# Local attention in strips of 32 queries by 64 keys, with the carried keys written by ScalarE

**Trace summary.** One profiled execution on the slowest core, in us unless ns is written; L12 is line 12 of the kernel. 1 busy time (PEld: TensorE's weight loads), 2 busy tenths in 40 slices (PEclk: granted clock), 3 DMA queues, 4 the chain that ended last, 5 costly groups with the idle time before them and its releaser, 6 DMA issues. The chain is left out here.

```text
span 5065.6 us, 141545 instructions
## 1 busy us (share of the span) xinstructions
PE 4828.9 (95%) x46192; PEld 3060.8 (60%) x46192; DVE 3798.8 (75%) x8349; ACT 3584.9 (71%) x10731; POOL 3573.6 (71%) x4474
## 2 busy tenths in 40 slices
PE   7999999999999998799999997999999999999997
PEld 4666666666666665344444444666666666666664
DVE  5888888788888786276666636888878788788885
ACT  4888888888888886123333335888888888888885
POOL 6988888888889885221222108888888888888884
PEclk8999999999999998599999988999999999999998
DMA  2122121221212211100000002122122221222211
GB/s 76 47 57 54 44 62 49 55 56 43 62 48 54 56 45 32 20 1 5 3 3 3 3 1 75 45 58 53 46 61 49 56 54 44 61 50 56 54 43 33
DMA packets 296784, 217.40 MB, mean 43 GB/s; under 512 B 81996, under 2 KB 293576, under 8 KB 295112
## 3 DMA queue, kind: packets, MB, share of 16 engines
q1 hardware_dynamic: 296008, 207.74, 16.3%
HBM read 40.83 MB, written 1.05 MB: 8 GB/s over the span
## 5 line engine op out<-in xcount | busy, mean ns | idle before, releaser
L541 POOL TENSOR_TENSOR inv<-ssm,neg_half 128x8 f32<-128x8 f32 x768 | 1365.4, 1778 | 118.5 <-DVE ssm L860 55.0
L555 POOL TENSOR_TENSOR rot<-t 128x256 f32<-128x256 f32 x1536 | 1123.3, 751 | 331.9 <-DVE t L849 263.2
L732 ACT ACTIVATE prob<-ps,nmx,inv 128x96 f32<-128x96 f32 x3072 | 1288.2, 434 | 55.0 <-DVE nmx L846 43.3
L628 PE MATMUL ps<-w_qkv,xs 128*128 128x512 f32 x1536 | 874.5, 652 | 58.6 <-issue 28.9
L835 DVE TENSOR_REDUCE mx<-ps 128x4 f32<-128x384 f32 x768 | 424.8, 553 | 375.9 <-PE ps L655 373.5
L1384 ACT ACTIVATE ptl<-ps_l 128x1024 f32<-128x1024 f32 (+1 forms) x288 | 280.0, 977 | 546.9 <-PE ps_l L1249 444.4
L732 ACT ACTIVATION_READ_ACCUMULATOR prob<-ps,nmx,inv 128x1 f32 x3072 | 632.5, 206 | 0.0
L725 ACT COPY vt<-ps 128x256 f32<-128x256 f32 x768 | 286.3, 373 | 465.9 <-PE ps L666 454.6
L819 DVE TENSOR_TENSOR t<-ps,tab_s 128x256 f32<-128x256 f32 x1536 | 573.8, 413 | 38.3 <-issue 31.1
L827 DVE TENSOR_TENSOR prob<-prob,rec 128x384 f32<-128x384 f32 x768 | 562.8, 733 | 26.4
L716 ACT ACTIVATE sq<-ps 128x512 f32<-128x512 f32 x768 | 472.7, 616 | 109.3 <-PE ps L628 107.9
(11 more groups left out here) (188 smaller groups left out, 8047.6 us busy)
## 6 DMA issues: line engine op xcount, KB each, us to landing
vs<-vt SPq DMA_DIRECT2D x768, 96.0 KB, 2.2
vs<-vt SPq DMA_DIRECT2D x768, 64.0 KB, 2.0
vs<-vt SPq DMA_DIRECT2D x768, 32.0 KB, 1.8
xs<-x_a SPq DMA_DIRECT2D x384, 32.0 KB, 1.9
w_qkv<-in_L_ffn_Wqkv SPq DMA_DIRECT2D x48, 256.0 KB, 3.9
w_qkv<-in_L_ffn_Wqkv SPq DMA_DIRECT2D x48, 128.0 KB, 3.1
w_o<-in_L_ffn_Wo SPq DMA_DIRECT2D x12, 512.0 KB, 4.4
w<-in_L_ffn_W SPq DMA_DIRECT2D x12, 341.0 KB
```

The source lines that it names most:

```text
L541: nc.gpsimd.tensor_tensor(inv[:, n % 4], ssm[:, n % 2], neg_half[:, 0:2 * HU], ALU.pow).then_inc(z["inv_ready"], 1)
L555: nc.gpsimd.tensor_tensor(rot[:, n % 4, half[w]], t1[:, n % 2, half[w]], t2[:, n % 2, half[w]], ALU.add).then_inc(z["rotated_" + w], 1)
L628: pe.matmul(ps[:, j % 2, :], xs[:, j // UT % 2, :], w_qkv[:, 0:2, u * 256:(u + 1) * 256], start=True, stop=True).then_inc(z["qk_ready"], 1)
L732: e = nc.scalar.activation(prob[:, n % 2, h, :], scores[:, h % 2, h // 2, :], ACT.Exp, scale=inv[:, n % 4, h:h + 1], bias=nmx[:, n % 2, h: ...
```

**Old kernel.**

- time, median of 3: 5066.45 us (5065.05 to 5066.81)
- span of the profiled execution: 5065.6 us
- TensorE matmul busy (PE): 4828.9 us, 95%
- TensorE weight load busy (PEld): 3060.8 us, 60%
- VectorE busy (DVE): 3798.8 us, 75%
- ScalarE busy (ACT): 3584.9 us, 71%
- GpSimd busy (POOL): 3573.6 us, 71%

**Task.**

```python
def look(t):                                   # each window of 32 sees itself and the window before
    p = jnp.pad(t, ((0, 0), (0, 0), (1, 0), (0, 0), (0, 0)))
    return jnp.concatenate([p[:, :, :nw], p[:, :, 1:]], axis=3)
bk2, bv2 = look(bk), look(bv)                  # 64 keys for 32 queries
mask = (it < jb) | (it > jb + w) | (jb == -1)
sim = jnp.einsum('bhwie,bhwje->bhwij', bq, bk2) * QK_SCALE
sim = jnp.where(mask, -jnp.finfo(sim.dtype).max, sim)
attn = jax.nn.softmax(sim, -1)
out = jnp.einsum('bhwij,bhwje->bhwie', attn, bv2)
```

**Modification.** The strip becomes 32 queries by 64 keys, 4 strips in a tile of 128. A head has 4 score matmuls (32 columns of weights, 64 streamed) and 4 product matmuls (64 contracted rows, 32 streamed) in place of 2 and 2. The probabilities of two heads lie side by side in 128 columns, so that a unit takes two turns in place of four, and the copy of the turned probabilities has 256 columns in place of 512. The products of a pair of heads lie on the upper and the lower 64 rows of the array; the output weights are loaded in an order to match. One strip of values is read where it lies; the other three are laid together by eight transfers for two units. The carried keys are copied, scaled, by ScalarE from the PSUM bank of the turned keys in place of by GpSimd from SBUF. In steady slots TensorE's waits for the products stand ahead of the last turn of queries and keys.

```diff
-STRIP = 64
+STRIP = 32
+STRIPS = P // STRIP
 SKEYS = STRIP + WIN
...
-        pt = sb("pt", [P, 2, HU, P])
+        pt = sb("pt", [P, 2, 2, P])
-        vs = sb("vs", [P, VR, 2, HU, DH])
+        vs = sb("vs", [P, VR, 3, 2, DH])
...
+            def value_strips(s, landed):
+                now, back = slice(s, s + 2), slice((s + UT) % VR, (s + UT) % VR + 2)
+                for r in range(2):
+                    lo, hs = 64 * r, slice(2 * r, 2 * r + 2)
+                    sp.dma_start(vs[lo:lo + WIN, now, 0], vt[P - WIN:P, back, hs]).then_inc(landed, 16)
+                    sp.dma_start(vs[lo + WIN:lo + SKEYS, now, 0], vt[0:STRIP, now, hs]).then_inc(landed, 16)
+                    sp.dma_start(vs[lo:lo + SKEYS, now, 1], vt[STRIP:3 * STRIP, now, hs]).then_inc(landed, 16)
+                    sp.dma_start(vs[lo:lo + SKEYS, now, 2], vt[64 - lo:P - lo, now, hs]).then_inc(landed, 16)
...
-                    sp.wait_ge(z["v_read"], (L + L0) * UNITS + (j + 1))
-                    sp.dma_start(vs[0:WIN, s, 0], vt[P - WIN:P, (s + UT) % VR]).then_inc(z[f"v_strips_{s % UT}"], 16)
-                    sp.dma_start(vs[WIN:SKEYS, s, 0], vt[0:STRIP, s]).then_inc(z[f"v_strips_{s % UT}"], 16)
-                    sp.dma_start(vs[0:SKEYS, s, 1], vt[WIN:P, s]).then_inc(z[f"v_strips_{s % UT}"], 16)
+                    if j % 2 == 1 or (part != "last" and j >= UNITS - UT - 2):
+                        sp.wait_ge(z["v_read"], (L + L0) * UNITS + (j + 1))
+                    if j % 2 == 1:
+                        value_strips((j - 1) % VR, z[strips_of(j, 0)])
...
-                if live(LAG_S + 1):
-                    m = (j - LAG_S - 1) % 8
-                    pool.wait_ge(z["s_ready"], done(LAG_S + 1))
-                    nc.gpsimd.tensor_tensor(qkt[:, (m + UT) % 8, 2:4, 0:WIN], qkt[:, m, 2:4, P:KEYS],
-                                            carry_f[:, 0:1].unsqueeze(2).to_broadcast([P, 2, WIN]), ALU.mult).then_inc(z["k_carried"], 1)
...
+            def products_free(L, j, part):
+                live, had, done = clock(L, j, part)
+                pe.wait_ge(z["pt_read"], done(LAG_O))
+                pe.wait_ge(z[strips_of(j, LAG_O)], strips_in(L, j, LAG_O))
+                pe.wait_ge(z["v_read"], done(LAG_V) if live(LAG_V) else (L + L0 + 1) * UNITS)
+                if had(LAG_O, 1):
+                    pe.wait_ge(z["ot_read"], done(LAG_O, 1))
...
                     for r in range(2):
-                        for b, st in ((0, 0), (1, 1), (0, 1), (1, 0)):
+                        for st, b in ((st, b) for st in range(STRIPS) for b in range(2)):
                             q0s, h0 = STRIP * st, 64 * b
                             mm = pe.matmul(scores[q0s:q0s + STRIP, b, r, :], qkt[h0:h0 + 64, n, r, WIN + q0s:WIN + q0s + STRIP],
                                            qkt[h0:h0 + 64, n, 2 + r, q0s:q0s + SKEYS], start=False, stop=True, skip_group_check=True)
...
-                    for h in range(HU):
-                        mm = pe.transpose(ps[0:SKEYS, 5, h * P:(h + 1) * P], prob[:, n % 2, h, :], ident[:, :])
+                    for b in range(2):
+                        mm = pe.transpose(ps[:, 5, b * P:(b + 1) * P], prob[:, n % 2, 2 * b:2 * b + 2, :].rearrange("p r j -> p (r j)"), ident[:, :])
                     mm.then_inc(z["pt_ready"], 1)
                 if live(LAG_T):
                     pe.wait_ge(z["k_normed"], done(LAG_T))
                     if had(LAG_T, 1):
                         pe.wait_ge(z["tr_read"], done(LAG_T, 1))
+                        pe.wait_ge(z["k_carried"], done(LAG_T, 1))
                     for m in range(4):
+                        if m == 3 and part == "steady":
+                            products_free(L, j, part)
                         mm = pe.transpose(ps[:, 4, m * P:(m + 1) * P],
                                           rot[:, (j - LAG_T) % 4, m * P:(m + 1) * P], ident[:, :])
...
-                    for r in range(HU // 2):
-                        for st in range(2):
-                            for b in range(2):
-                                h = 2 * r + b
-                                mm = pe.matmul(ps[64 * b:64 * b + 64, 6, 256 + r * P + st * STRIP:256 + r * P + (st + 1) * STRIP],
-                                               vs[0:SKEYS, n, st, h, :], pt[0:SKEYS, n % 2, h, st * STRIP:(st + 1) * STRIP],
+                    for b in range(2):
+                        for st in range(STRIPS):
+                            for r in range(2):
+                                rows = slice(64 * r, 64 * r + 64)
+                                v = vt[rows, n, 2 * r + b, :] if st == 2 * r + 1 else vs[rows, n, {0: 0, 2: 1}.get(st, 2), b, :]
+                                mm = pe.matmul(ps[rows, 6, 256 + b * P + st * STRIP:256 + b * P + (st + 1) * STRIP],
+                                               v, pt[rows, n % 2, b, st * STRIP:(st + 1) * STRIP],
                                                start=True, stop=True, skip_group_check=True)
...
                     act.wait_ge(z["tr_ready"], done(LAG_T))
-                    if had(LAG_T, 6):
-                        act.wait_ge(z["s_ready"], done(LAG_T, 6))
-                        act.wait_ge(z["k_carried"], done(LAG_T, 6))
+                    if had(LAG_T, 4):
+                        act.wait_ge(z["s_ready"], done(LAG_T, 4))
                     nc.scalar.copy(qkt[:, n, :, WIN:KEYS], ps[:, 4, :].rearrange("p (a t) -> p a t", t=P)).then_inc(z["tr_read"], 1)
+                    nc.scalar.activation(qkt[:, (n + UT) % 8, 2:4, 0:WIN], ps[:, 4, :].rearrange("p (a t) -> p a t", t=P)[:, 2:4, P - WIN:P], ACT.Copy,
+                                         scale=carry_f[:, 0:1]).then_inc(z["k_carried"], 1)
...
-                    nc.scalar.copy(pt[0:SKEYS, n % 2].rearrange("p a t -> p (a t)"), ps[0:SKEYS, 5, :]).then_inc(z["pt_read"], 1)
+                    nc.scalar.copy(pt[:, n % 2].rearrange("p b t -> p (b t)"), ps[:, 5, 0:2 * P]).then_inc(z["pt_read"], 1)
```

More of the change, by code:

```diff
@@ L374, in window_stack @@
         L0 = k * DEPTH
-        WQ, WV, WO, SC, WFF = 16, 16, 16, 16 * 6, 16 * 12
+        WQ, WV, WO, SC, WFF, VS = 16, 16, 16 * 4, 16 * 6, 16 * 12, 16 * 8
         heads_qk = lambda t: t.rearrange("p (q h d) -> p q h d", q=2, h=HU)
@@ L394, in tile_no, with strips_of @@
             return (L + L0) * TILES + (k + t + 1)
+        def strips_of(j, lag):
+            return f"v_strips_{(j - lag) // 2 % 4}"
         def strips_in(L, j, lag):
-            return ((L + L0) * (UNITS // UT) + ((j - lag) // UT + 1)) * 48
+            return ((L + L0) * (UNITS // 8) + ((j - lag) // 8 + 1)) * VS
         def tokens_in(L, tile):
@@ L444, in output_weights @@
             def output_weights(L):
-                sp.dma_start(w_o[:, :, :], i["L0_ffn_Wo"][bass.ds(L, 1)].rearrange("a (c p) n -> p (a c) n", p=P)).then_inc(z["wo_in"], 16)
+                src = i["L0_ffn_Wo"][bass.ds(L, 1)].rearrange("a (u r b d) n -> r d (a u) b n", r=2, b=2, d=DH)
+                for r, b in ((0, 0), (0, 1), (1, 0), (1, 1)):
+                    sp.dma_start(w_o[64 * r:64 * r + 64, b::2, :], src[r, :, :, b]).then_inc(z["wo_in"], 16)
             def attention_scales(L):
@@ L687, in slot @@
                     n = (j - LAG_O) % 8
[L688 to L692, removed]
-                    for r in range(HU // 2):
-                        for st in range(2):
-                            for b in range(2):
-                                h = 2 * r + b
-                                mm = pe.matmul(ps[64 * b:64 * b + 64, 6, 256 + r * P + st * STRIP:256 + r * P + (st + 1) * STRIP],
-                                               vs[0:SKEYS, n, st, h, :], pt[0:SKEYS, n % 2, h, st * STRIP:(st + 1) * STRIP],
+                    if part != "steady":
+                        products_free(L, j, part)
+                    for b in range(2):
[5 more added lines that the diff above has]
+                                               v, pt[rows, n % 2, b, st * STRIP:(st + 1) * STRIP],
                                                start=True, stop=True, skip_group_check=True)
@@ L723, in slot @@
                     if had(LAG_V, UT):
-                        act.wait_ge(z[f"v_strips_{n % UT}"], strips_in(L, j, LAG_V + UT))
+                        act.wait_ge(z[strips_of(j, LAG_V + UT)], strips_in(L, j, LAG_V + UT))
                     nc.scalar.copy(vt[:, n], ps[:, 6, 0:256].rearrange("p (h d) -> p h d", h=HU)).then_inc(z["v_read"], 1)
@@ L731, in slot @@
                     for h in range(HU):
-                        e = nc.scalar.activation(prob[:, n % 2, h, :], scores[:, h % 2, h // 2, :], ACT.Exp, scale=inv[:, n % 4, h:h + 1],
-                                                 bias=nmx[:, n % 2, h:h + 1], accum_out=sums[:, n % 2, h:h + 1])
+                        at = 2 * (h % 2) + h // 2
+                        e = nc.scalar.activation(prob[:, n % 2, at, :], scores[:, h % 2, h // 2, :], ACT.Exp, scale=inv[:, n % 4, h:h + 1],
```

(1 more changed line is left out.)

**Forecast.** The prediction took TensorE's time per unit, times 768 units, to bound the kernel. Turns -0.17, mask -0.05, earlier wait -0.10, products +0.38 and scores +0.06 summed to +0.12 us a unit, +92 us: 5160 us, between 4880 and 5330.

**Effect.** Change in run time: +3.4%.

The change makes the kernel slower: 5237.07 us (median of 4 runs, 5235.28 to 5244.75) against 5065.94 us, a ratio of 1.0344 (95% interval 1.0330 to 1.0357), +171 us. The profiled execution spans 5236.6 us.

What follows compares the result with a forecast made beforehand.

Steps and rivals of the forecast that it cites:

- TensorE sets the pace of the windowed layers: Windowed layers, 600 to 1200 us: TensorE busy 587 of 600 us, so its time per unit times 768 units counts.
- the work taken from the other engines: Work taken from GpSimd, 0.30 us a unit, and shorter exponentials and copies were claimed to lie off the path.
- Fewer turns of the probabilities: TensorE's turns per unit: two of four go, 0.43 us becomes about 0.26, claimed -0.17 us.
- A narrower mask: Mask matmuls on TensorE shrink from 192 to 128 columns, claimed about -0.05 us a unit.
- The products: TensorE's product passes double, 16 more weight loads at one per 27 ns cost 0.43 us; claimed net +0.38 a unit.
- the 0.05 us taken off for shorter streams: In the products, shorter streams were claimed to give back 0.05 us a unit of the 0.43 for added loads.
- The strongest way to a faster kernel: Streamed columns, not weight loads, pace the products: -0.32 us a unit, about 4820 us; any faster result had chance 0.36.
- The scores: TensorE's score passes double, with weights half as wide spread over eight parts; claimed +0.06 us a unit.
- a mean pace of 20 ns between starts: Score matmuls: the start pace before the change, 20 ns, from which +0.06 us for twice as many was taken.
- The earlier wait: Ahead of the products: hides some of the 0.17 us that weight loads idle, claimed -0.10 us a unit.
- The carried keys on ScalarE: The copied carry was claimed to lie off the path, ScalarE having some 0.9 us a unit to spare.
- The forecast sum per unit: All TensorE terms per unit in the windowed layers together: +0.12 us, times 768 units +92 us.

**Why the prediction was right in direction and too small in size.**

The main cause of the +171 us is the products of probabilities and values. They grew from 0.615 to 1.052 us a unit, +338 us in all, while the mask, the scores and the turned probabilities together got 276 us shorter. The strips of 32 queries double the number of weight loads, each still of 64 columns, and the products use only two parts of TensorE's array (the upper half of the rows with the left half of the columns, the lower with the right), so each part loads 16 times a unit, where each of the two parts before (the two halves of the columns) loaded 8 times. With the products of the changed kernel spread over all four parts, 8 loads in each, they took 0.598 us and the kernel 5001 us; with only half of the weight columns in each load (and half of the sums left out) they took 0.625 us.

Point by point:

- TensorE sets the pace of the windowed layers: right. It is busy 574 of 600 us after the change, and the work taken from the other engines gained nothing that shows.
- Fewer turns of the probabilities, forecast at -0.17 us a unit: right, and a little more came. The group went from 0.437 to 0.218 us, -0.22, or -167 us.
- A narrower mask, forecast at -0.05: right, 0.258 to 0.205 us.
- The products, forecast at +0.38: the mechanism, weight loads that set the pace in two parts of the array, was right, and the size 0.06 low. The pace of one load per 27 ns is two parts loading side by side, and it held: 16 more loads at 27 ns make 0.43 us, and 0.437 was measured. What missed is the 0.05 us taken off for shorter streams, which gave nothing back: in each part one pass follows another after 58 ns both with 64 streamed columns (before) and with 32 (after). By the kernel with four parts, 8 loads less in each part saved 0.454 us, 57 ns a load; by the kernel with half of the columns a column costs 0.83 ns, 53 ns for 64. Sixteen such loads in a row, with what stands before and after them, make the 1.05 us. The Trainium skill, page "TensorE: Matmul & The Clock Gate", section "LDWEIGHTS (loading the stationary operand)", gives a load's time as its columns divided by 1.2, in ns, whatever the contracted rows; the measured 0.83 ns a column agrees.
- The strongest way to a faster kernel (about 4820 us, which lay below the stated range), that streamed columns pace the products: it does not hold. The streamed columns stayed as they were when the weight columns were halved, and 0.43 us went.
- The scores, forecast at +0.06: the sign was wrong. They fell from 0.491 to 0.384 us, although their passes doubled too. The prediction went on from a mean pace of 20 ns between starts, which belongs to four parts and 96 streamed columns. By the start times a part began its next score pass after 83 ns before the change and after 56 ns behind it, where 64 columns are streamed; and as the passes go round eight parts in place of four, each part still has four. Four times those 27 ns is the 0.107 us that went. The Trainium skill, page "TensorE: Matmul & The Clock Gate", section "Wait — 56ns, not 53.3ns?", states that start to start never drops below about 25 ns, however few columns are streamed. Within one part of the array the shortest pace here is 32 ns; from one part to the next the starts lie about 7 ns apart, and there the measurement decides.
- The earlier wait, forecast at -0.10: this step failed. The 0.17 us of idle weight loads ahead of the products had not lengthened anything: the four turns of queries and keys take 0.53 us with and without the earlier wait in the slots with a feed-forward step. In the about 300 slots without one the last turn now stands behind a wait for ScalarE's copy of this slot's values, and the turns take 0.84 us. Two kernels that differ only in the place of these waits were 55 us apart.
- Not foreseen: the load of the output weights stands on one queue behind eight value transfers issued together for two units and two token transfers, and takes 4 issues of 0.62 us in place of one. TensorE waited 49.4 us for it in place of 5.6, in 10 waits of about 5 us, and behind each the granted clock was at half (1.2 GHz) for some microseconds, in which the output projection took 3.2 to 3.6 us in place of 1.78. With that load issued one slot earlier the waits and the slow projections were gone and the kernel took 5178.8 us, 58 less.
- The carried keys on ScalarE were put off the path. The value projection now waits 12.3 us in 37 times for ScalarE's copy of the products' sums, which stands behind the new 0.35 us of the carry. No run isolates the carry.

The forecast sum per unit was +0.12 us. It came out as +0.22 (171 us over 768): scores 0.15 better (-0.09 for +0.06), turns of the probabilities 0.05 better, products 0.06 worse, the early wait 0.20 worse (0.10 not gained, 0.10 lost), and 0.04 more in the projections, where the wait for the output weights lies. So the terms missed by -0.20 and by +0.30, and that the total came as near as it did is in part luck: two signs were wrong, in opposite directions.

With the products in four parts and the early load together the kernel took 4921 us, 2.9% less than before the change. So the smaller strips are a gain in another arrangement. The early load alone was not tried on the kernel before, where TensorE waited 5.6 us for these weights; and the four-part kernels also put half of the sums into another PSUM bank, which was not tried by itself.

**What to carry to other kernels.**

Count passes per part of the array, not passes in all, and price each by the longer of its weight columns and its streamed columns. Splitting matmuls finer is cheap where it shortens both or goes round more parts (the scores), and dear where it repeats full-width loads in few parts (the products). Before a wait is moved ahead of work to hide it, look for the slots in which what it waits for comes last, and for whether the idle time to be hidden lengthened anything. When transfers are bundled on one queue, look at what stands behind the bundle; here each wait of about 5 us also cost TensorE half of its clock for some microseconds behind it.

**What was not expected of the hardware.**

The passes of a group start in rounds, one pass in each part of the array, about 7 ns from one part to the next. From round to round the start times give (medians):

```
                                  parts   weight columns   streamed columns   ns a round
scores before the change             4          64                96              83
scores after the change              8          32                64              56
products before the change           2          64                64              58
products after the change            2          64                32              58
products spread over four parts      4          64                32              58
products with half the columns       2          32                32              32
```

Each round takes 0.83 ns for each column of the longer of the two, and 3 to 5 ns more, however many parts take part. A streamed fp32 column costs 0.83 ns elsewhere too: two passes of 512 in the projection of queries and keys take 0.962 us, two of 256 in that of the values 0.536. So loads and streams of the parts run side by side, and in a part the next load runs beside the stream.

A bf16 matmul of 32 by 64 with one streamed column, alone between fp32 groups, cost 0.12 us from its start to that of the next group. What sets this time is not shown.
